# Loading one gathered tile row by row in five steps of sixteen, in pieces of 32 rows

## The diff under test

The steps with a tile loaded by rows are now those at places 3, 6, 9, 12 and 15 of every sixteen (without the last step of a layer), 64 in a layer instead of 51. The 64 rows of an engine are issued in two pieces of 32 in place of four of 16, and a piece loads its addresses into 32 registers at once. Both engines take the pieces in the order of a common schedule, `pieces_between`: a piece q of step m is due at m - 5 + 1.6 q, in steps.

```diff
-PIECES = 4
-AHEAD_OF = 5
+PIECES = 2
 PIECE = (128 - SP_ROWS) // PIECES
 SINGLE_SEMS = 4
-SINGLES = GROUPS - 1
+SINGLE_STEPS = [m for m in range(STEPS - 1) if m % 16 in (3, 6, 9, 12, 15)]
+SINGLES = len(SINGLE_STEPS)
...
-            return m % GROUP == GROUP - 1 and m // GROUP < SINGLES
+            return m in SINGLE_STEPS
...
-                here = offsets[m // GROUP:m // GROUP + 1, at:at + PIECE]
+                here = offsets[nth_single(0, m):nth_single(0, m) + 1, at:at + PIECE]
...
-        def pieces_at(m):
-
-            due = [(m + AHEAD_OF - q, q) for q in range(PIECES)]
-            if m == 0:
-                due = [(GROUP - 1, q) for q in range(PIECES) if GROUP - 1 + q <= AHEAD_OF]
-            return [(at, q) for at, q in due if at < STEPS and has_singles(at)]
+        def pieces_between(a, b):
+
+            return [(m, q) for m in SINGLE_STEPS for q in range(PIECES) if a <= max(5 * m - 25 + 8 * q, 0) < b]
...
-            return l * SINGLES + m // GROUP
+            return l * SINGLES + SINGLE_STEPS.index(m)
...
                     for g in range(2, GROUPS):
-                        single_rows(sp, mybir.EngineType.SP, l, GROUP * (g - 2) + GROUP - 1, 0, SP_ROWS, sp_singles)
+                        for m, q in pieces_between(0 if g == 2 else 5 * (GROUP * (g - 1) - 6), 5 * (GROUP * g - 6)):
+                            single_rows(sp, mybir.EngineType.SP, l, m, PIECE * q, PIECE, sp_singles)
...
-                    single_rows(sp, mybir.EngineType.SP, l, STEPS - 1 - GROUP, 0, SP_ROWS, sp_singles)
+                    for m, q in pieces_between(5 * (GROUP * (GROUPS - 1) - 6), 5 * STEPS):
+                        single_rows(sp, mybir.EngineType.SP, l, m, PIECE * q, PIECE, sp_singles)
...
-                        for at, q in pieces_at(m):
+                        for at, q in pieces_between(5 * m, 5 * m + 5):
                             single_rows(act, mybir.EngineType.Activation, l, at, SP_ROWS + q * PIECE, PIECE, act_singles)
```

More of the change, by code:

```diff
@@ L177, in build @@
         both = pre_all[:].rearrange("p s g f -> p (s g f)")
-        raw_nodes = zr[0:GROUPS, 0:128].bitcast(I32)
-        offsets = p_src[ROW_SLOTS].rearrange("p t f -> p (t f)")[0:GROUPS, 0:128].bitcast(I32)
+        raw_nodes = zr[0:SINGLES, 0:128].bitcast(I32)
+        offsets = p_src[ROW_SLOTS].rearrange("p t f -> p (t f)")[0:SINGLES, 0:128].bitcast(I32)
         first_i = both[0:STEPS // 2, 0:2 * BLOCKS * 128].bitcast(I32)
@@ L1587 @@
         "src": src.transpose(2, 0, 1, 3).reshape(128, STEPS, EDGE_TILES),
-        "src_single": src[GROUP - 1::GROUP, BLOCKS - 1, :, RUN - 1],
+        "src_single": src[SINGLE_STEPS, BLOCKS - 1, :, RUN - 1],
         "dst": dst[place].transpose(2, 0, 1, 3).reshape(128, STEPS, EDGE_TILES),
```

## The computation

```python
h = node_features @ enc_W + enc_b
for l in range(N_LAYERS):
    cat = jnp.concatenate([h[src], h[dst], edge_features], axis=-1)
    m = jax.nn.relu(cat @ msg_W1[l] + msg_b1[l]) @ msg_W2[l] + msg_b2[l]
    agg = jax.ops.segment_sum(m, dst, num_segments=n_nodes)
    h = _gru_cell(agg, h, gru_Wih[l], gru_Whh[l], gru_bih[l], gru_bhh[l])
out = jax.nn.relu(h @ ro_W1 + ro_b1) @ ro_W2 + ro_b2
```

## The kernel as it stood

| what | before |
|---|---|
| median of 3 runs | 9808.1 us (9802.88 to 9822.17) |
| the profiled execution | 9808.94 us, span 9807.1 us |
| GpSimd busy | 4620.8 us (47%) |
| VectorE busy | 3512.3 us (36%) |
| TensorE busy | 2808.1 us (29%) |
| ScalarE (ACT) busy | 345.3 us (4%) |
| indirect gathers | 4830, 951 ns each |
| row loads issued by SP, by ACT | 9792, 9792 |

### One profiled run, no edit

How to read it: one execution, slowest core, us unless ns; L and a number is a source line. 1 busy time by engine, 2 the same in 40 slices (tenths; PEclk the granted TensorE clock), 3 DMA queues, 4 the chain that set the end, 5 groups by cost and what they waited for, 6 DMA issues and landing times.

```text
span 9807.1 us, 71434 instructions
## 1 busy us (share of the span) xinstructions
PE 2808.1 (29%) x6986; PEld 1532.7 (16%) x6986; DVE 3512.3 (36%) x4596; ACT 345.3 (4%) x542; POOL 4620.8 (47%) x4865
## 2 busy tenths in 40 slices
PE   2323232323332322222222222232222222222223
PEld 1111111111111111111111111121111111111111
DVE  2333333333333323333333333332333333333334
ACT  0000000000000000000000000000000000000001
POOL 5444444444444344444444444435454445444443
PEclk6555555555555555555555555555555555555555
DMA  3111111111111111111111111111111111111110
GB/s 83 31 31 31 31 31 31 31 30 28 31 31 31 28 29 31 28 31 29 30 30 30 30 30 30 30 29 28 31 31 31 30 31 31 30 30 30 30 30 24
DMA packets 350333, 307.50 MB, mean 31 GB/s; under 512 B 148483, under 2 KB 236553, under 8 KB 349463
## 3 DMA queue, kind: packets, MB, share of 16 engines
q0 software_dynamic: 155328, 159.81, 7.8%
q1 hardware_dynamic: 117167, 109.08, 3.9%
q10 hardware_dynamic: 77328, 33.96, 1.3%
HBM read 279.43 MB, written 22.83 MB: 31 GB/s over the span
## 4 chain that ended last, share of the span: by engine, by line
SPq 59%; issue 38%; DVE 2%; PE 1%; DMA 1%; ACT 0%; DVEq 0%; ACTq 0%
SPq L441 47%; SPq L437 7%; SPq L603 2%; SPq L594 1%; SPq L495 1%; DVE work_ps L1413 1%; SPq L591 1%; DVE folds L1429 0%; DMA q_tab<-p_src 0%; DVE p_src L1410 0%; DMA p_src<-p_tab 0%; SPq L610 0%; SPq L617 0%; PE bank L929 0%; SPq L623 0%
## 5 line engine op out<-in xcount | busy, mean ns | idle before, releaser
L734 POOL DMA_INDIRECT p_src<-p_tab,idx_all x4830 | 4594.9, 951 | 5105.4 <-DVE work_ps L1413 3428.3
L885 PE MATMUL bank<-hot,folds 128*128 128x96 f32 x2496 | 647.1, 406 | 4132.3 <-issue 2197.4
L1410 DVE TENSOR_TENSOR p_src<-work_ps,p_src 128x512 f32<-128x512 f32 x624 | 427.0, 684 | 3571.6 <-DMA p_src<-p_tab 3110.4
L885 PEld LDWEIGHTS bank<-hot,folds 128*128 128x128 f32 x2496 | 520.6, 290 | 4396.7 <-issue 2342.8
L872 PE MATMUL work_ps<-w_edges,msg 128*128 128x512 f32 x1248 | 1100.0, 980 | 67.6 <-DMA windows_sb<-q_tab 33.8
L1424 DVE SCALAR_TENSOR_TENSOR work_ps<-work_ps,rel 128x1024 f32<-128x1024 f32 x624 | 768.7, 1232 | 21.5
L1413 DVE TENSOR_TENSOR work_ps<-p_src,bank 128x1024 f32<-128x1024 f32 x624 | 766.9, 1229 | 21.4
L1429 DVE TENSOR_REDUCE folds<-work_ps 128x256 f32<-128x1024 f32 x624 | 758.0, 1215 | 0.1
L882 PE MATMUL bank<-hot,counts 128*34 128x96 bf16 x416 | 68.2, 259 | 2234.2 <-issue 1195.6
L1439 DVE TENSOR_TENSOR sums<-bank,sums 128x96 f32 x624 | 158.2, 254 | 784.3 <-remote 589.8
L882 PEld LDWEIGHTS bank<-hot,counts 128*34 128x34 bf16 x416 | 26.9, 107 | 2354.9 <-issue 1273.8
(11 more groups left out here) (157 smaller groups left out, 1603.7 us busy)
## 6 DMA issues: line engine op xcount, KB each, us to landing
p_src<-p_tab ACTq DMA_DIRECT2D x9792, 0.2 KB
p_src<-p_tab SPq DMA_DIRECT2D x9792, 0.2 KB
p_src<-p_tab,idx_all POOLq DMA_INDIRECT x4830
msg<-in_edge_k SPq DMA_DIRECT2D x156, 256.0 KB
pick<-rel_tab SPq DMA_DIRECT2D x312, 96.0 KB
windows_sb<-q_tab ACTq DMA_DIRECT2D x312, 24.0 KB
windows_sb<-q_tab SPq DMA_DIRECT2D x312, 24.0 KB
pick<-q_tab ACTq DMA_DIRECT2D x312, 24.0 KB
```

Of the source, the lines that this page charges most:

```text
L734: pool.indirect_dma_start(out=p_src[r][0:rows, t, :], out_offset=None, in_=p_tab[l][0:NODES, :], in_offset=bass.IndirectOffsetOnAxis(ap=id ...
L885: last = nc.tensor.matmul(fold_ps, folds[:, b, :], hot_all[n % 2][:, s * BLOCKS + b, 1:WINDOW + 1], start=(b == 0), stop=(b == BLOCKS - 1))
L1410: nc.vector.tensor_tensor(rows, edge_ps[k % 2], rows, ALU.add).then_inc(with_edge, 1)
```

## A guess before measuring

SP's instruction queue was taken to bound the kernel: 799 us of added rows, less 38 us for fewer gathers, plus 110 us of register loads, gave 870 us, taken as 840: 10650 us, between 10200 and 11050.

## Timing with the edit

Slower: a run takes 8.0% more time than it did.

| what | after |
|---|---|
| median of 8 runs | 10582.41 us (10561.92 to 10610.01) |
| before, same chip, median of 8 runs | 9802.33 us (9780.47 to 9822.17) |
| ratio, 95% interval | 1.0798 (1.078 to 1.0816) |
| the profiled execution's span | 10596.2 us |
| VectorE / GpSimd busy | 3501.1 us (33%) / 4583.1 us (43%) |

The change costs 780 us. What follows is the page after the change: the chain of waits by engine and by line, then the costliest groups with their count, busy time, mean of one in ns, and the idle time before them with what ended most of it.

A forecast was written before the change was run, and what follows sets the result against it.

The forecast's parts named there:

- The price of an added row: SP's and ACT's queues: 2496 more rows each fall into the cheap stretch with GpSimd idle, at 0.32 us, 799 us.
- The register loads: SP's queue: 384 loads of 32 at an estimated 2.3 us, 880 us in place of 770 us for 612 of 16.
- The strongest rival: Loads of 32 cost no more than 16, dear rows become rare, GpSimd's 39 gathers decide: about 9750 us; faster had 0.08.
- The price of a row during gathers: SP's row issue while GpSimd gathers or gathers land: 1.39 us a row; 39 fewer gathers, 49 us less, worth 38 us.
- The step that failed: SP's queue: finer spacing and rows issued some steps earlier take away no work, so little expected; no size given.

The follow-up runs named there:

- run 7: Not a follow-up run: the text reads "into a run", meaning a run of gathers, then "7 of 1623" of SP's rows, in the kernel before.

## Looking back

### Why the prediction was right on the time, and where its reasons fell short

**The main cause: a full queue was given 25% more rows.** SP and ACT load the rows of some tiles one by one, each row by a DMA of its own, in pieces that each begin with one load of addresses into registers. In the kernel before, nearly the whole chain of waits is SP's issue of these loads (SP's queue 59%, gaps in which no wait shows 38%). With SP's pieces of 32 and ACT's pieces of 16 held fixed, going from four to five row tiles in sixteen steps alone took the kernel from 9758 to 10680 us, 922 us, and the chain was SP's again (58% and 36%). The forecast of 10650 us for the changed kernel rested on that and lies 68 us above the 10582 us measured.

That the total came so near is in part luck. The forecast reasoned with SP's queue and VectorE's wait for the rows. In the changed kernel itself ACT's queue holds 29% of the chain and SP's 27%, and taking the fifth tile back out of it gave only 226 us.

**The price of an added row was right.** The forecast let 2496 added rows per engine fall into the stretches where GpSimd stands idle, at 0.32 us each, 799 us. From the kernel before to the changed one the starts of SP's rows under 0.5 us apart grew by 2527. For the step of 922 us, from four to five tiles, the sum is 799 us of rows, 78 loads of 32 registers more on SP at 2.147 us (167 us), and 39 gathers less (49 us of their time, worth 41 us): 925 us. So close a fit is partly chance, since in that step the starts under 0.5 us apart grew by 2324 and not by 2496.

**The register loads were put a little too high.** The forecast had 880 us for 384 loads of 32 in place of 770 us for 612 of 16. By the medians in the traces, SP's are 384 x 2.145 = 824 us and 612 x 1.229 = 752 us, so 72 us more and not 110. The strongest rival, that a load of 32 costs no more than one of 16 and that slow rows become rare when they are issued further ahead, did not come about: a load of 32 takes 1.75 times as long, and SP's starts over 0.5 us apart went only from 3588 to 3557.

**The price of a row during gathers was too low.** The forecast put 1.39 us, read from two neighbouring issues, for all the time in which GpSimd gathers or its gathers land. Over a longer stretch with gathers 14 rows took 27.48 us, 1.96 us each, while 6 rows in the first microseconds of that run of gathers took 1.89 us. It mattered little for the sum, since only 39 gathers went, but with 617 gathers left out of the changed kernel its time fell by 710 us, where 1.39 us would give 596 us.

**The step that failed was to expect little of the order.** The forecast said that finer spacing and earlier rows take no work from SP and so would do little. At four row tiles in sixteen steps the new order on ACT, two pieces of 32 rows behind neighbouring steps, costs 598 us: 10356 us with it, 9758 us with ACT's rows spread over four steps in pieces of 16 again. The rows stand ahead of an activation that TensorE needs, TensorE waits 3128.5 us for it, and VectorE 3154.8 us for TensorE; with the rows spread these waits are 12.0 and 78.5 us. At five tiles this cost does not come on top: undoing ACT's order there took the time from 10582 up to 10680 us. The costs of count and order therefore don't add. At five tiles with ACT's rows spread VectorE waits 5167.3 us for rows; in the changed kernel it waits 2892.6 us for rows and 2235.5 us for TensorE, 5128.1 us together. Read by its total alone, the change would look explained by the count; read by the 226 us that the fifth tile gives back in the changed kernel, the count would look like a side matter.

**What stays open.** Whether the size of ACT's pieces or their places made the 598 us was not separated. The node update repeats every eight steps, so with row tiles at every fourth step ACT's rows always stand before the same activations, and with five tiles in sixteen at changing points of the update; no run moved the places alone.

Why ACT's order is 97 us better at five tiles wasn't isolated. ACT issues 384 loads of 32 there in place of 768 of 16, at medians of 2.186 and 1.287 us some 149 us less, but with ACT's rows spread the chain is SP's for 58% and ACT's for 3%, so this saving alone need not explain it.

The register loads on SP don't show in full in the times either. At four tiles SP's larger pieces, with ACT as before, took 105 us off its loads by the medians, and the kernel took 41 us less than the kernel before. At five tiles, with ACT in pieces of 16 both times though not behind the same steps, SP's pieces of 32 instead of 16 took 126 us off its loads and the times are 10680 and 10683 us.

The Trainium skill says in "DMA: Bandwidth & Descriptors", section "Issuing engines are not separate DMA queues", that issuing from several engines at once only saves the sequencers' time to initiate the DMAs, which is usually small beside the DMA itself. In this case's trace that time is what counts for the kernel: with 256 bytes to a DMA and 12288 row loads on each of two engines, the two queues and the gaps between instructions hold 92% of the chain (29%, 27% and 36%).

### What to carry to other kernels

Before moving work off a busy-looking engine, ask whether it is the one that others wait for: GpSimd was busy 47% of the span and waited on VectorE, which waited for the rows from the queues that were to take GpSimd's work. A queue that only issues DMAs shows no busy time, so look for an engine that waits for nothing and for the line that its consumers wait for. When such a queue also carries activations, the size and place of each burst count beside the number of loads, and two costs of this kind must be undone both together and one by one, since either can hide the other.

### What the runs showed of the hardware

In a stretch from 3.6 us after the start of a run of GpSimd's gathers until they had landed, instructions on SP went some 0.70 us each, register moves included, and a row cost SP 1.96 us; with GpSimd idle it costs 0.32 us. ACT's instructions are 0.70 us apart in that stretch too, from some microseconds later on. Over the whole kernel before, of SP's rows in the first 3 us of a run of gathers 627 of 796 still start under 0.5 us before the next, and of those more than 8 us into a run 7 of 1623 (a run is a row of gathers with less than 0.6 us between them).

So a gather is paid for though GpSimd has slack: in one run 1.15 us came back for each of the 617 left out, against 0.95 us and 0.30 us of gap, 1.25 us, that it takes up on GpSimd. What makes the issue slow in these stretches wasn't tried.

A load of registers grows with their number: 0.49 us for 4, 1.23 us for 16, 2.15 us for 32 on SP (medians).
